# Prologue of a transformer layer: ScalarE, VectorE and cast orders changed, and the latent weight asked for at once

## The chip, the cores and the metric

The kernel runs on the 8 cores of one Trainium2 chip. Each core computes one of the 8 sequences of the batch, with its own copy of the program and no exchange with the others, so the cores differ only in how their transfers fare. A time is the device time of the slowest core in microseconds.

## The reference

One pre-norm layer on a sequence of 2048 tokens and 2048 features: attention with 16 heads of 128, whose keys and values come from a latent of 512, and then a feed-forward part with 8192 hidden features. The products are in bf16.

```python
xn = _layernorm(x)
q = _rmsnorm((xn @ wq).reshape(b, s, H, DK), q_norm_w)       # rope on the first 64 of 128
latent = xn @ w_kv_down                                      # 2048 -> 512
v = latent @ wv
k = _rmsnorm(concat([rope(latent @ w_k_rope), latent @ w_k_nope]), k_norm_w)
x = x + softmax(causal(q @ k.T / sqrt(DK))) @ v @ wo
h = _layernorm(x) @ W1.T
x = x + gelu(clip(round(h / 0.1), -32768, 32767) * 0.1) @ W2.T
```

## The kernel before

Every engine runs a program written out by hand; semaphores link them, and nothing reorders. The x of a core is cut into 16 **row blocks** x0 to x15 of 128 tokens (1 MB each, f32). The kernel has four parts: a **prologue** up to the first scores, an attention part of 294 slots (one score tile of 1024 columns on TensorE per slot, with projection pieces between), the rest of the output projection, and the feed-forward part. The last two are in steps of row blocks 15 down to 0 and of 128-column weight tiles.

In the prologue a row block c goes through these steps. SP loads it (`load_x`, L532) into one of four buffers `xa`, of which only two are used from block 12 on. VectorE takes its statistics (`stats`, L767 to L773), GpSimd raises the variance to the power -0.5 (`ln_pow`, L635), VectorE makes the shift (`shift`, L780), and ScalarE applies both (`apply`, L1061, 2.09 us). TensorE transposes the result in two halves (`ln_t`, L1155 and L1161). ScalarE copies the first half out of its bank (`first_half`, L1088) and VectorE the second (`ln_copy`, L785). Then come the matmuls: the **latent** product L (`lat_mm`, L1181, 64 matmuls of 128 columns against `wkv`), the **query** product Q of the first four heads (L1188, 16 matmuls of 512 columns against `wqa`), and for earlier blocks keys K (L1209) and values V (L1215). `evac` on ScalarE takes results out: `latT` (L1068) for L, `vt` (L1072) for V, and for Q and K a square `sqf` (L1079) and a copy `tok` (L1083). A Q tile is then reduced and turned on VectorE (`reduce_rope`, L821 to L839), GpSimd takes the root (`root`, L667), VectorE scales (`norm`, L846 and L848), TensorE transposes `tok` (`trans`, L1240), and VectorE takes that out (`t_out`, L869 for Q, L873 for K). All these transposes share bank 7, so each waits until the one before has been taken out (`s_TE`).

TensorE's order is: `ln_t` of blocks 0 to 3; L of blocks 0 to 3 together, a quarter of `wkv` at a time; Q of blocks 0 to 3 together, a quarter of `wqa` at a time, with `ln_t(4)` ahead of the last quarter. After that there is one **stage** s = c - 18 for each block c, from -14 (c = 4) to -3 (c = 15): L of c, `ln_t(c + 1)`, a `trans`, Q of c, a `trans`, K, V. Stages -2 and -1 hold what is left.

Transfers run on two kinds of queue. SP's queue carries x0 to x3 at once, then four small loads of norm weights (`qwc`, `kwc`, `qwb`, `kwb`, which VectorE's `tables` wait for on `d_sm`), then x4 once the last quarter of `wkv` is there. GpSimd's queue converts f32 to bf16 on the way: `wkv` and `wqa` in four pieces each, `wk`, `wv` (`load_cast`, L609), and the **casts** (`cast`, L615), 128 pieces of W1 and W2 that are read as f32 and written back to DRAM as bf16 for the feed-forward part. `CAST` says after which stage or slot the casts go out: two after each of the stages -13 to -4, three in eight slots up to slot 193, every sixth slot from 222 on, and 27 (`CAST_LEFT`) in the feed-forward part. A block x(c) that reuses a buffer is asked for when `apply` of the block before it in that buffer is done (`s_ln`).

## Time and profile before

| what | value |
|---|---|
| time, median of 3 runs | 2861.91 us (2860.28 to 2862.26) |
| time of the profiled execution | 2866.64 us |
| its span on the slowest core (core 4) | 2865.1 us |
| spans of the cores | 2851.1 to 2865.1 us |
| TensorE busy with matmuls | 2739.6 us, 96% of the span |
| VectorE, ScalarE, GpSimd busy | 953.9, 698.9, 409.0 us |
| granted TensorE clock, mean | 0.99 |

The profile is that of the slowest core. Its page says for each group of instructions how long they took and what ended the idle time ahead of them; the timeline has them in order of time; the chain of waits goes back from the last instruction to what released each step. The span is 1.5 us shorter than the time of the same execution. All times below count from the start of the span.

### The profile page before, as it was taken

The numbers are of one execution on the slowest core, as the hardware profiler recorded it, in microseconds if no ns is written. First come the engines' busy times: TensorE is split into PE (matmuls) and PEld (weight loads), VectorE is DVE, ScalarE is ACT, GpSimd is POOL, SyncE is SP. The second block draws the span as 40 slices with busy tenths as digits, with TensorE's granted clock in tenths as the row PEclk, the third lists the DMA queues.
The fourth block names the chain that finished last, engine by engine and source line by source line (L and its number), as shares of the span: only waits on it lengthen the run. The fifth ranks groups of instructions, "written<-read, shape, count | busy, mean of one in ns | idle before, by whom it ended". The sixth has DMA issues, their size and how long they took to land.

```text
span 2865.1 us, 46135 instructions; the slowest of 8 cores (2851.1 to 2865.1 us)
## 1 busy us (share of the span) xinstructions
PE 2739.6 (96%) x16384; PEld 1420.8 (50%) x16384; DVE 953.9 (33%) x2217; ACT 698.9 (24%) x885; POOL 409.0 (14%) x711
## 2 busy tenths in 40 slices
PE   4888999999899999999999999999999999999999
PEld 3555656656566444444444444444444444444444
DVE  3655575665635444331002331001332001332000
ACT  2445666666564111110000111000111000111000
POOL 1345464554600000000000000000000000000000
PEclk8999999999999999999999999999999999999999
DMA  9497755675942447999755445565445655445562
GB/s 208 90 133 111 105 90 97 93 115 90 141 118 81 169 156 187 239 201 209 237 184 166 151 154 173 190 196 169 154 149 167 198 183 179 153 155 168 179 197 89
DMA packets 114619, 445.63 MB, mean 156 GB/s; under 512 B 13792, under 2 KB 20192, under 8 KB 106208
## 3 DMA queue, kind: packets, MB, share of 16 engines
q1 hardware_dynamic: 90432, 335.72, 36.8%
q0 software_dynamic: 14752, 90.19, 21.9%
q10 hardware_dynamic: 9216, 16.78, 1.6%
q8 instruction: 141, 2.31, 0.3%
q14 instruction: 78, 0.64, 0.1%
HBM read 499.25 MB, written 100.66 MB: 209 GB/s over the span
## 4 chain that ended last, share of the span: by engine, by line
PE 88%; POOL 3%; DVE 2%; issue 2%; DMA 2%; DVEq 1%; ACT 1%; POOLq 0%; ACTq 0%; SPq 0%
PE b L1445 15%; PE sp L1445 15%; PE b L1417 15%; PE sp L1417 15%; PE b L1188 6%; PE sp L1397 5%; PE b L1312 3%; PE sp L1283 3%; PE b L1225 2%; POOL rs L667 1%; DMA xa<-x 1%; PE b L1181 1%; PE b L1240 1%; PE b L1215 1%; DVEq L822 1%
## 5 line engine op out<-in xcount | busy, mean ns | idle before, releaser
L1129 ACT ACTIVATE act<-t 128x512 bf16<-128x512 f32 x256 | 161.3, 630 | 1382.0 <-DVE t L1032 1382.0
L1445 PE MATMUL b<-wr,act 128*128 128x512 bf16 x2048 | 443.3, 379 | 0.0
L1445 PE MATMUL sp<-wr,act 128*128 128x512 bf16 x2048 | 443.3, 379 | 0.0
L1417 PE MATMUL sp<-ln2T,wr 128*128 128x512 bf16 x2048 | 442.5, 379 | 0.0
L1417 PE MATMUL b<-ln2T,wr 128*128 128x512 bf16 x2048 | 442.4, 379 | 0.0
L1116 ACT ACTIVATE pt<-sp,nb 128x1024 bf16<-128x1024 f32 (+2 forms) x288 | 306.6, 1068 | 219.2 <-PE sp L1283 202.4
L1445 PEld LDWEIGHTS b<-wr,act 128*128 128x128 bf16 x2048 | 200.4, 98 | 241.6
L1445 PEld LDWEIGHTS sp<-wr,act 128*128 128x128 bf16 x2048 | 200.4, 98 | 241.6
L1417 PEld LDWEIGHTS b<-ln2T,wr 128*128 128x128 bf16 x2048 | 200.4, 98 | 241.6
L1417 PEld LDWEIGHTS sp<-ln2T,wr 128*128 128x128 bf16 x2048 | 200.3, 98 | 241.4
L1312 PEld LDWEIGHTS b<-vt,pt 128*128 128x128 bf16 x2176 | 147.2, 98 | 76.1 <-issue 18.4
L1312 PE MATMUL b<-vt,pt 128*128 128x129 bf16 x2176 | 174.0, 221 | 11.4 <-DVE avt L897 11.2
L1027 DVE TENSOR_SCALAR t<-b 128x512 f32<-128x512 f32 x128 | 88.5, 692 | 278.4 <-PE b L1417 278.4
L1027 DVE TENSOR_SCALAR t<-sp 128x512 f32<-128x512 f32 x128 | 88.5, 692 | 275.9 <-PE sp L1417 275.9
L667 POOL TENSOR_TENSOR rs<-se,half 128x4 f32<-128x4 f32 x128 | 140.4, 1097 | 245.2 <-DVE se L823 245.2
L1049 DVE TENSOR_TENSOR xr<-sp,xr 128x512 f32<-128x512 f32 x32 | 22.1, 692 | 418.8 <-PE sp L1445 418.8
L1049 DVE TENSOR_TENSOR xr<-b,xr 128x512 f32<-128x512 f32 x32 | 22.1, 692 | 418.8 <-PE b L1445 418.8
L1188 PE MATMUL b<-wqa,lb 128*128 128x512 bf16 x640 | 157.6, 382 | 3.6 <-DVE vt L857 3.5
L1032 DVE TENSOR_SCALAR t<-t 128x512 f32<-128x512 f32 x256 | 109.3, 427 | 42.8 <-issue 42.6
L1283 PE MATMUL sp<-qT,kT 128*128 128x256 bf16 x768 | 120.7, 274 | 2.6 <-issue 2.6
L1240 PE MATMUL b<-ident,tok 128*128 128x128 bf16 x512 | 51.2, 224 | 46.8 <-DVE tok L848 22.6
L821 DVE TENSOR_REDUCE ss<-sqf 128x4 f32<-128x512 f32 x128 | 86.7, 678 | 22.7 <-ACT sqf L1079 22.3
(154 smaller groups left out, 2303.7 us busy)
## 6 DMA issues: line engine op xcount, KB each, us to landing
wr<-w1b SPq DMA_DIRECT2D x256, 512.0 KB, 3.3
wr<-w2b SPq DMA_DIRECT2D x256, 512.0 KB, 4.1
w1b<-w1p POOLq DMA_DIRECT2D x64, 512.0 KB, 7.2
w2b<-w2p POOLq DMA_DIRECT2D x64, 512.0 KB, 8.8
xa<-x SPq DMA_DIRECT2D x16, 1024.0 KB, 12.0
xd<-x SPq DMA_DIRECT2D x16, 1024.0 KB, 5.5
x2s<-xd SPq DMA_DIRECT2D x16, 1024.0 KB, 3.8
xr<-x2s SPq DMA_DIRECT2D x64, 256.0 KB, 4.9
```

The costliest lines, as they stand in the source:

```text
L667: g.tensor_tensor(rs[m % 4], se[m % 4], half, OP.pow).then_inc(s_rs, 1)
L821: v.tensor_reduce(ss[m % 4], sqf, axis=AX, op=OP.add).then_inc(s_sq, 1)
L1027: v.tensor_scalar(t1[k % 2], bank[4 * (tb % 2) + fc % 4], M32, -M32, OP.add, OP.add).then_inc(s_f1a, 1)
L1032: v.tensor_scalar(t2[k % 2], t1[k % 2], 32767.0, -32768.0, OP.min, OP.max).then_inc(s_f1b, 1)
L1116: s.activation(pt[n % 3][:, lo:hi], pair[n % 2][:, lo:hi], AF.Exp, bias=nb, scale=ROOT_DK).then_inc(s_exp, 1)
L1129: s.activation(act[:, fc, :], t2[fc % 2], AF.Gelu_apprx_tanh, scale=0.1).then_inc(s_gel, 1)
L1188: return t.matmul(bank[BANK[e]], lb[:, tc, dc, :], (wqb if g == 1 else wqa)[:, dc, :], start=(dc == 0), stop=(dc == 15))
L1283: mm = t.matmul(o[:, p * 256:p * 256 + 256], key, q_block(4 * g + hh, 2 * qq, 2), start=True, stop=True)
L1312: mm = t.matmul(bank[4][:, qc * 129:qc * 129 + 129], pt[n % 3][:, at:at + 128], vt[:, kt, hh, :], start=(first and qc == qcs[0]), stop=(fi ...
L1397: mm = t.matmul(bank[wi % 4], q_block(h, c, 1), wo_of(dq, h), start=(h == 0), stop=(h == 15))
L1417: mm = t.matmul(bank[4 * (tb % 2) + fc % 4], wt[:, dc * 128:(dc + 1) * 128], ln2T[:, dc, (3 - tb) * 512:(4 - tb) * 512], start=(dc == 0), ...
L1445: return t.matmul(bank[b0 + tcl], act[:, fc, tcl * 128:(tcl + 1) * 128], wt[:, fs * 512:(fs + 1) * 512], start=(fc == 0), stop=(fc == 63))
```

## The change

Six things are changed.

1. **`wkv` first.** GpSimd asks for the four pieces of `wkv` as its very first instructions, ahead of the constants, instead of after `ln_pow(0)`. SP asks for x0 and x1 at once, for x2 when piece 1 of `wkv` is there, and for x3 when piece 2 is; the small loads and x4 follow as before.
2. **TensorE, latent by pairs.** L of blocks 0 and 1 goes quarter by quarter after `ln_t(1)`; then `ln_t(2)`, L of 2, `ln_t(3)`, L of 3. `ln_t(4)` stands ahead of the third quarter of Q, not the fourth.
3. **ScalarE.** `first_half(3)` and the four `latT` evacuations no longer stand behind `apply(4)`.
4. **VectorE.** `stats(5)` and `shift(5)` go ahead of `ln_copy(4)`, `stats(6)` ahead of the first `reduce_rope`; the first two `t_out` go between the norms of the first four Q tiles. In stages -5 to -1 the copy and the first `t_out` go ahead of the reductions of the keys. From slot 0 on `norm` goes ahead of `t_out`, which changes something in 6 slots.
5. **GpSimd.** `ln_pow(4)` to `ln_pow(6)` go ahead of all four roots.
6. **Casts.** Fourteen instead of twenty in the prologue, none after stages -8, -7 and -4; every fourth slot instead of every sixth from 222 to 288; five more in the output projection after `ln2_pow(5)` to `(9)`; 19 instead of 27 in the feed-forward part.

```diff
-for _s in range(-13, -3):
+for _s in (-13, -12, -11, -10, -9, -6, -5):
     for _ in range(2):
...
-for _s in range(1, 270):
-    if (_s % 8 in (1, 4, 6) and _s < 194) or (_s >= 222 and _s % 6 == 0):
+for _s in range(1, 290):
+    if (_s % 8 in (1, 4, 6) and _s < 194) or (_s >= 222 and _s % 4 == 0):
...
-            for c in range(4):
+            load_x(0)
+            load_x(1)
+            for c in (2, 3):
+                sy.wait_ge(d_kv[c - 1], 16)
                 load_x(c)
...
+            for p in range(4):
+                load_cast(wkv[:, 4 * p:4 * p + 4, :], wkv_h[:, 4 * p:4 * p + 4, :], d_kv[p])
             g.iota(tb_pos, pattern=[[128, 16]], base=0, channel_multiplier=1,
...
             for i in range(NLN, 16):
                 ln2_pow(g, i)
-            for j, k in enumerate(CAST_LEFT):
+                if 5 <= i <= 9:
+                    cast(NCAST + i - 5)
+            for j, k in enumerate(CAST_LEFT[5:]):
...
+                evs = T_AT.get(s, [])
+                red = RED.get(s, [])
+                late = c + 3 >= 16
+                for m in red[:1]:
                     reduce_rope(m)
                     if ON_DVE[m]:
                         norm(m)
-                if 5 < c + 1 < 16:
+                if not late:
+                    for m in red[1:]:
+                        reduce_rope(m)
+                        if ON_DVE[m]:
+                            norm(m)
+                if c + 1 < 16:
                     ln_copy(c + 1)
-                evs = T_AT.get(s, [])
                 for kind, a, b in evs[:1]:
                     t_out(kind, a, b)
-                if c + 3 < 16:
+                if late:
+                    for m in red[1:]:
+                        reduce_rope(m)
...
             t.wait_ge(s_cst, 1)
-            for k in range(4):
-                ln_t(k)
+            ln_t(0)
+            ln_t(1)
             for p in range(4):
                 t.wait_ge(d_kv[p], 16)
-                for c in range(4):
+                for c in range(2):
...
+            for c in (2, 3):
+                ln_t(c)
+                t.wait_ge(s_lEa, c + 1)
+                t.wait_ge(s_lEb, c + 1)
+                for dc in range(16):
+                    mm = lat_mm(c, dc)
+                mm.then_inc(s_pj, 1)
             for p in range(4):
-                if p == 3:
+                if p == 2:
                     ln_t(4)
```

The order of the instructions at three places follows. First ScalarE at the start: `lna` is `apply` (with `xa_46` x0 or x4, `xa_47` x1 or x5 and so on), `lb` is `first_half`, `latT` the evacuation of a latent block. Before:

```order
L1061 ACTIVATE lna_118<-xa_48,nm_136,rr_134 128x2048
L1088 ACTIVATE lb<-sp 128x1024
L1061 ACTIVATE lna_119<-xa_49,nm_137,rr_135 128x2048
L1088 ACTIVATE lb<-sp 128x1024
L1061 ACTIVATE lna_118<-xa_46,nm_136,rr_134 128x2048
L1088 ACTIVATE lb<-sp 128x1024
L1068 ACTIVATE latT<-sp 128x4x128 x2
L1068 ACTIVATE latT<-b 128x4x128 x2
```

Now:

```order
L1108 ACTIVATE lb<-sp 128x1024 x2
L1088 ACTIVATE latT<-sp 128x4x128 x2
L1081 ACTIVATE lna_118<-xa_48,nm_136,rr_134 128x2048
L1108 ACTIVATE lb<-sp 128x1024
L1081 ACTIVATE lna_119<-xa_49,nm_137,rr_135 128x2048
L1108 ACTIVATE lb<-sp 128x1024
L1088 ACTIVATE latT<-b 128x4x128 x2
L1081 ACTIVATE lna_118<-xa_46,nm_136,rr_134 128x2048
```

The `lb` of block 3 stood behind the `lna` of x4 and now stands ahead of it, and so do all four `latT`.

Second, VectorE around the first `t_out` (`qT<-b,qwc`), after the norm of the second Q tile (`tok_121`). Before:

```order
L848 TENSOR_TENSOR tok_121<-tok_121,rs_147 128x4x96
L785 COPY lb<-sp 128x1024
L767 BN_STATS bn_128<-xa_48 128x6 x4
L769 BN_AGGR mv_130<-bn_128 128x2
L773 TENSOR_SCALAR ve_132<-mv_130 128x1
L821 TENSOR_REDUCE ss_140<-sqf 128x4
...
L848 TENSOR_TENSOR tok_122<-tok_122,rs_148 128x4x96
L821 TENSOR_REDUCE ss_141<-sqf 128x4
...
L848 TENSOR_TENSOR tok_123<-tok_123,rs_149 128x4x96
L780 SCALAR_TENSOR_TENSOR nm_136<-mv_130,rr_134 128x1
L869 TENSOR_SCALAR qT<-b,qwc 128x4x128
```

Now:

```order
L850 TENSOR_TENSOR tok_121<-tok_121,rs_147 128x4x96
L787 COPY lb<-sp 128x1024
L871 TENSOR_SCALAR qT<-b,qwc 128x4x128
L823 TENSOR_REDUCE ss_140<-sqf 128x4
...
L850 TENSOR_TENSOR tok_122<-tok_122,rs_148 128x4x96
L782 SCALAR_TENSOR_TENSOR nm_136<-mv_130,rr_134 128x1
L871 TENSOR_SCALAR qT<-b,qwc 128x4x128
```

The first `t_out` stood behind the statistics of x6 and two more norms and now stands right behind the second norm and a copy.

Third, GpSimd after stages -9 and -8 (`w1b<-w1p` are casts, `rr` is `ln_pow`, `rs` a root). Before:

```order
L635 TENSOR_TENSOR rr_134<-ve_132,half 128x1
L615 DMA w1b<-w1p 16x16384 x2
L667 TENSOR_TENSOR rs_148<-se_144,half 128x4
...
L635 TENSOR_TENSOR rr_135<-ve_133,half 128x1
L615 DMA w1b<-w1p 16x16384 x2
L667 TENSOR_TENSOR rs_146<-se_142,half 128x4
```

Now:

```order
L640 TENSOR_TENSOR rr_134<-ve_132,half 128x1
L618 DMA w1b<-w1p 16x16384 x2
L670 TENSOR_TENSOR rs_148<-se_144,half 128x4
...
L640 TENSOR_TENSOR rr_135<-ve_133,half 128x1
L670 TENSOR_TENSOR rs_146<-se_142,half 128x4
```

The pair of casts after stage -8 is gone; the pair after stage -7 goes in the same way.

## Rows read from the trace of the kernel before

**Rows 1.** Spans of the cores: us, mean granted TensorE clock.
```profile
core 1: 2851.1 us, clock 0.991
...
core 4: 2865.1 us, clock 0.988
```

**Rows 2.** A stretch: busy us (count) of PE, PEld, DVE, ACT, POOL; clock, DMA share, GB/s.
```profile
1100.00:1200.00 100.00, 100.00 (x477) 45.84 (x476) 33.49 (x60) 18.53 (x30) 4.96 (x10) 1.00 1.02 240
```

**Rows 3.** Waits of PE, 0 to 257 us: total us, times, longest.
```profile
PE b L1181 <- ACT lb L1088: 19.6, 1, 19.6
...
PE b L1240 <- DVE qT L869: 15.9, 4, 9.6
...
PE b L1240 <- DVE tok L848: 15.2, 3, 11.1
```

**Rows 4.** The chain that ended last: start us, us, what.
```profile
35.33 11.23 DMA xa<-x
...
171.86 20.55 DMA xa<-x
```

**Rows 5.** Timeline: start us, us, engine, line, operation [idle before <- releaser].
```profile
3.13 0.57 SPq L537 DMA_DIRECT2D qwc<-qw  x1
...
5.02 0.47 SPq L541 DMA_DIRECT2D kwb<-kwr  x1
...
10.42 2.34 POOL L609 DMA_DIRECT2D wkv<-wkvp  x4
...
20.27 0.54 POOL L609 DMA_DIRECT2D wv<-wvp  x1
...
46.65 2.47 DVE L767 BATCH_NORM_STATS2 bn<-xa 128x6 f32<-128x512 f32 x4 [5.16 <-DMA xa<-x]
...
51.35 2.09 ACT L1061 ACTIVATE lna<-xa,nm,rr 128x2048 bf16<-128x2048 f32 x1 [22.84 <-DVE nm L780]
...
54.61 1.86 PE L1181 MATMUL b<-lb,wkv 128*128 128x128 bf16 x16 [19.63 <-ACT lb L1088]
```

**Rows 6.** A stretch of the prologue, as in rows 2.
```profile
70.00:75.00 5.00, 5.00 (x25) 2.29 (x24) 0.00 (x0) 0.00 (x0) 0.00 (x0) 1.00 0.00 0
```

**Rows 7.** Timeline around the first transposes of query tiles.
```profile
81.68 1.03 PE L1188 MATMUL b<-wqa,lb 128*128 128x512 bf16 x4
...
86.31 0.57 ACT L1079 ACTIVATE sqf<-b 128x512 f32<-128x512 f32 x1
...
92.68 0.55 DVE L848 TENSOR_TENSOR tok<-tok,rs 128x384 bf16<-128x384 bf16 x1
...
103.75 0.58 PE L1240 MATMUL b<-ident,tok 128*128 128x128 bf16 x4 [9.61 <-DVE qT L869]
...
119.45 3.73 PE L1181 MATMUL sp<-lb,wkv 128*128 128x128 bf16 x64
```

**Rows 8.** Timeline around the load of row block 14.
```profile
164.21 1.09 POOL L615 DMA_DIRECT2D w1b<-w1p  x2
...
192.51 2.47 DVE L767 BATCH_NORM_STATS2 bn<-xa 128x6 f32<-128x512 f32 x4 [12.13 <-DMA xa<-x]
```

**Rows 9.** Timeline of PE, the later stages of the prologue.
```profile
200.79 5.61 PE L1188 MATMUL sp<-wqa,lb 128*128 128x512 bf16 x16
...
251.81 0.58 PE L1240 MATMUL b<-ident,tok 128*128 128x128 bf16 x4 [4.93 <-DVE qT L869]
```

**Rows 10.** DMA issues, 0 to 200 us: KB each, median us from issue to landing.
```profile
wv<-wvp POOLq DMA_DIRECT2D x1, 512.0 KB, 42.0
...
kwb<-kwr SPq DMA_DIRECT2D x1, 64.0 KB, 31.9
qwc<-qw SPq DMA_DIRECT2D x1, 0.5 KB, 19.5
```

**Rows 11.** The same part of the page, over the whole span.
```profile
xd<-x SPq DMA_DIRECT2D x16, 1024.0 KB, 5.5
```

**Rows 12.** Timeline of SP in the output projection.
```profile
951.77 0.33 SPq L557 DMA_DIRECT2D xd<-x  x1
```

More of the change, by code:

```diff
@@ L637, in gpsimd_prog @@
             ln_pow(0)
-            for p in range(4):
-                load_cast(wkv[:, 4 * p:4 * p + 4, :], wkv_h[:, 4 * p:4 * p + 4, :], d_kv[p])
             ln_pow(1)
@@ L682, in gpsimd_prog @@
             g.tensor_tensor(brt, bnd, posh, OP.pow).then_inc(s_brt, 1)
-            ln_pow(4)
-            ln_pow(5)
-            for m in RED_LATE[:2]:
-                root(m)
-            ln_pow(6)
-            for m in RED_LATE[2:]:
+            for k in range(4, 7):
+                ln_pow(k)
+            for m in RED_LATE:
                 root(m)
@@ L934, in shift2 @@
                                        OP.mult, OP.mult).then_inc(s_n2, 1)
-            for k in range(4):
+            for k in range(2):
                 stats(k)
                 shift(k)
-                if k >= 1:
-                    ln_copy(k - 1)
-            ln_copy(3)
+            ln_copy(0)
+            ln_copy(1)
+            for k in (2, 3):
+                stats(k)
+                shift(k)
+                ln_copy(k)
             tables()
@@ L945, in vector_prog @@
             shift(4)
-            ln_copy(4)
             stats(5)
             shift(5)
+            ln_copy(4)
+            stats(6)
             v.wait_ge(s_cst, 3)
-            for m in RED_LATE[:2]:
-                reduce_rope(m)
-                norm(m)
-            ln_copy(5)
-            stats(6)
-            for m in RED_LATE[2:]:
-                reduce_rope(m)
-                norm(m)
-            for s in range(-14, 0):
+            for j in range(4):
+                if j == 2:
+                    ln_copy(5)
+                    t_out(*T_AT[-14][0])
+                if j == 3:
+                    shift(6)
+                    t_out(*T_AT[-14][1])
+                reduce_rope(RED_LATE[j])
+                norm(RED_LATE[j])
+            stats(7)
+            for s in range(-13, 0):
                 c = s - P0
@@ L988, in vector_prog @@
                         wo_add(PROJ[e][2], bank[BANK[e]], (s_pj, e + 1))
+                for m in NORM.get(n, []):
+                    if ON_DVE[m]:
+                        norm(m)
                 for kind, x, y in T_AT.get(n, []):
@@ L993, in vector_prog @@
                         wo_stats(PROJ[e][2])
-                for m in NORM.get(n, []):
-                    if ON_DVE[m]:
-                        norm(m)
                 for m in RED.get(n, []):
@@ L1091, in scalar_prog @@
             apply(0)
-            for k in range(4):
-                apply(k + 1)
+            apply(1)
+            first_half(0)
+            first_half(1)
+            for e in ENDED[-15][:2]:
+                evac(e)
+            for k in (2, 3):
+                apply(k)
                 first_half(k)
-            for e in ENDED[-15][:4]:
+            for e in ENDED[-15][2:4]:
                 evac(e)
+            apply(4)
             first_half(4)
@@ L1317, in tensor_prog @@
             t.wait_ge(s_cst, 1)
-            for k in range(4):
-                ln_t(k)
+            ln_t(0)
+            ln_t(1)
             for p in range(4):
                 t.wait_ge(d_kv[p], 16)
-                for c in range(4):
+                for c in range(2):
                     if p == 0:
```

4 lines of the change are left out of this document (3 added, 1 removed).

## The prediction

> **What bounds the kernel now.** I read the spans of the cores first, then TensorE's waits, then the timeline of the prologue. The slowest core is core 4 with 2865.1 us, the fastest needs 2851.1 [rows 1]. From the output projection on TensorE has no idle time: in the stretch shown it is busy for 100 of 100 us while the transfer engines are busy too [rows 2]. What can be won lies in the prologue, up to the first scores at 257 us. There TensorE's longest waits are 19.6 us in one piece for a copy by ScalarE, 15.9 us in four for `t_out` on VectorE (one of 9.6) and 15.2 us in three for `norm` on VectorE (one of 11.1) [rows 3]. Whatever the prologue saves should reach the end whole, since all later work, the casts of attention included, is counted from slots.
>
> The 19.6 us: TensorE stops in the latent product until 54.61, when the first half of x3's transposes has been copied. ScalarE could have copied at 30, but `apply(4)` stands ahead in its program; this waits for x4, which is asked for when `wkv` is complete at 35.33 and lands 11.23 us later [rows 4]; statistics follow at 46.65 and `apply` at 51.35 [rows 5]. Transfers do not bound there: from 70 to 75 us they move nothing, while TensorE works off its backlog [rows 6].
>
> The 9.6 us: the second transposed Q tile waits for the first `t_out`, at 103.75 [rows 7], which stands behind three more norms and the statistics of x6. The 11.1 us: x14, asked for at 171.86, takes 20.55 us to land [rows 4], beside casts issued at 164.2 and after; VectorE stands still for 12.13 us in its program [rows 8], and TensorE restarts at 200.79 with the sixteen Q matmuls in 5.61 us [rows 9] instead of some 3.6.
>
> **The change part by part: when x4 lands.** Until x4, transfers decide. On GpSimd's queue ten pieces (`wkv`, `wqa`, `wk`, `wv`) are issued before 21 us and the last lands at 20.3 + 42.0 = 62.3; `wkv` is complete at 35.3, so the other six took 27.0, or 4.5 us each [rows 4, 5, 10]. On SP's queue the small loads land one per piece of the other queue: `qwc` at 3.1 + 19.5 = 22.6, `kwb`, three later, at 5.0 + 31.9 = 36.9, which is 4.8 us each [rows 5, 10]. Then x4 took 46.6 - 36.9 = 9.7.
>
> Now `wkv` is issued at 1.1 instead of 10.42 [rows 5]. Piece 0 may land at 10, piece 1 at 14.5, 2 at 19, 3 at 23.7; x1 lands near 13, x2 (asked for at 14.5) near 20, x3 (asked for at 19) near 25, `qwc` at 29, `kwb` 14.3 later at 43, and x4 9.7 later at 53. The quarters of `wqa` land from 28 to 42. Bounds for x4: 50 if x2 and x3 are served as if alone, 60 if each shares two pieces' time. So x4 lands some 6 us later than before, and the question is what hides that.
>
> **TensorE up to Q.** The constants wait for four issues, 2.34 us [rows 5], so statistics begin near 8.7 instead of 6.7. Two blocks are transposed by 23. L of 0 and 1 is 128 matmuls: at the lower clock 16 took 1.86 us (116 ns each) [rows 5], at the higher 64 took 3.73 (58 ns each) [rows 7]. Some 40 at the lower and the rest at the higher clock make 9.7 us, to 33. ScalarE evacuates and applies x2, `ln_t(2)` follows at 36, L of 2 ends at 41, L of 3 at 46. The first half of Q, 32 matmuls of 512 columns at 216 ns (four start every 0.86 us), ends at 53. Then `ln_t(4)` stands in the way: x4 at 53, and, as before from 46.6 to 53.4, 6.9 us until `apply(4)` is done: 59.9. A new wait of 6.8 us, with the other half of Q queued behind. `ln_t(4)` and the second half, partly at the lower clock, take 9 us, to 69; before, the last four matmuls of Q ended at 82.7 [rows 7]. The statistics of x5 and x6 (landed near 57 and 60) now stand ahead of that, so ScalarE's first square is at 66.3 rather than 86.31 [rows 7].
>
> **To stage -12.** From the first square to the end of the second norm were 6.9 us (86.31 to 93.23) [rows 7], and stay so: it is done at 73.2, a copy and `t_out` end at 74.5. TensorE has L of 4, `ln_t(5)`, a transpose and Q of 4 first and comes to the second transpose at 77.2, so the wait of 9.6 is gone: 77.4 against 103.75. It doesn't all stay. VectorE's next work is two more tiles at 3.1 us, the statistics of x7, a Q and a K tile; the third `t_out` comes at 91 where TensorE wants it at 87.5, and the fourth costs 2.4 more. Stage -12 begins at 96.0 instead of 119.45 [rows 7]: **23.4 us**. If x4 lands at 60 it is 16, if at 50 it is 26, below which TensorE's own arrival at 53 binds.
>
> **x14.** No cast follows stages -8 and -7, so x14 meets only the end of the pair issued at 164.21 [rows 8]. Its load takes 20.55 us among casts [rows 4]; a row block in the output projection takes 5.5 [rows 11]. Six us beside casts do a third of it, the rest takes about 3, so 9 to 10 us in all. VectorE wants it 8.5 us after the request (192.51 - 12.13 - 171.86). Of the 11.1 us, one stays; the 2 us of matmuls at the lower clock [rows 9] go as well: **12 us**, from 4 (casts of -9 drag it to 17 us) to 13.
>
> **The last stages.** The second transposes of stages -3 and -2 wait for a `t_out` that stood behind two or three reductions, the longest 4.93 us [rows 9]. Now the K tile's root on GpSimd comes next, about 3 us earlier; with 1.2 in stage -3 this is **4 us**, from 1 to 6. The 6 swaps in attention and ScalarE's unchanged part there I put at nothing, plus or minus 2, since each moves a norm past one copy.
>
> **The casts moved later.** Slots 222 to 288 take 17 casts instead of 8, and five follow in the output projection. What queues behind them are the loads of `xd` on the other queue. They land in 5.5 us [rows 11]. The one issued at 951.77 [rows 12] is for a row block that begins near 981, since a block's four tiles of 16 matmuls at 216 ns and its transposes take 14.7 us and three buffers rotate: 29 us of cover, more than the 20.55 that x14 took among casts. Cost nothing; without that cover, the landing beyond 29 us, once a block.
>
> The sum on core 4 is 23.4 + 12 + 4 = 39.4. The slowest core of eight need not gain as much: core 1 ends 14.0 us ahead of core 4 [rows 1], so luck with transfers and waits spreads the cores, and another may be last when core 4 has lost its stall. I take off 3 for that, by choice: 36.4. The profiled execution took 2866.64 for its span of 2865.1 and lies 4.7 above the median of 2861.91. So an execution like it would take 2830.2, and the median is forecast at **2825.5, say 2826**.
>
> **A rule weighed.** The six pieces after `wkv` took 4.5 us each although x4 and x5 moved beside them [rows 4, 5, 10]; x seemed to ride along. The Trainium skill, "DMA: Bandwidth & Descriptors", section "Issuing engines are not separate DMA queues", says that loads issued from different engines run on the same 16 DMA engines and interleave, so that spreading them saves only issue time. By that rule asking early moves no byte sooner, which is rival (a); the trace speaks for half of it, since the small loads did wait for the pieces.
>
> **Rivals.** (a) *A fixed rate in bytes.* By 35.3 us four blocks and four pieces of 1 MB (f32 read) had landed, 4.3 us per MB. If that rate holds, x4 comes after four blocks, ten pieces and itself, 15 MB: at 64 us. It costs 11 more than my sum: 2837. For it: no transfer idles before the last piece, only after, as from 70 us on [rows 6]. Against: by 62.3 sixteen MB had landed, 3.8 per MB, which gives 50 to 58 for 13 to 15 MB. (b) *x14 is still late*, since two casts in flight suffice: only 4 of the 12 us come: 2834; with an x4 at 62 too, 2843. (c) *x4 early and the slow cores gain fully*: 2817. (d) *No net change*: the wait goes but `ln_t(4)` ahead of the third quarter and a VectorE that is now behind in every stage take it back. It needs VectorE to hold TensorE up for 3 us in all twelve stages, where now from 119.45 on most stages run without a wait: 2862. (e) *Slower*: the denser casts push the `xd` loads beyond the 29 us of cover [rows 12]. From there each us counts per block; a landing at 40 us over the five blocks with a cast costs 55, less 36 won: 2881. Against it, the 20.55 us is the worst of a denser time.
>
> **How the numbers follow.** Forecast, 2818 to 2833: 0.62. (a) 0.14, (b) 0.10, (c) 0.06, (d) 0.04, (e) 0.04. The range leaves out (d), (e) and what lies outside (b)'s worst and (c): 2815 to 2844. A difference within 0.2%, 5.7 us, is what a measurement of this kernel can't tell from none. Faster 0.92, same 0.04, slower 0.04.
>
> **What would show it.** TensorE has no wait of 19.6 us for L1181's copy, but one of about 7 before `ln_t(4)`, near 53 to 60; the second Q transpose is at 77; stage -12 begins near 96; VectorE waits under 2 us for x14; the first scores are near 218 to 222; from there to the end the distance is the same as before within 3 us. The forecast fails if x4 lands past 60, if the statistics of x14 wait over 5 us, or if TensorE idles in the output projection.

## The result, and the profile after the change

The median is 2845.16 us (4 runs, 2840.94 to 2848.91) where the kernel before needs 2862.09 in the same session (4 runs). The ratio is 0.994 with a 95% interval of 0.9922 to 0.9958: faster by 16.9 us. The forecast was 2826, with a range up to 2844. The direction is right, the gain less than half of the 36.4 forecast, and the time lies 1.2 us outside the range. The profiled execution took 2848.91 us and is the slowest of the four. Some executions show a lower granted clock on the cores of one die and are longer; the medians, spans and gains from here on leave such executions out, and where a profile has such a die its cores are left out.

Against [rows 1], the spans of the cores after the change:

```profile
core 4: 2847.4 us, clock 0.990
core 5: 2831.2 us, clock 0.994
```

Core 4 is last again, with a span shorter by 17.7 us. The mean of the eight spans fell from 2859.0 to 2837.4.

Against [rows 3], what TensorE waited for on core 4 from 0 to 231 us (total us, times, longest):

```profile
PE sp L1181 <- ACT lna L1081: 26.3, 3, 15.4
...
PE b L1266 <- POOL tok L678: 6.3, 4, 3.3
PE b L1266 <- DVE qT L871: 5.2, 2, 4.0
```

The piece of 19.6 us and the one of 11.1 are gone. The 15.4 is the first block, which nothing precedes. The other two of the first row are 5.3 us ahead of `ln_t(2)` and 5.6 us ahead of `ln_t(4)`. The second row is new: TensorE waits four times for a key tile that GpSimd norms.

Against [rows 4], the transfers on the chain that ended last (start, us):

```profile
3.31 22.68 DMA wkv<-wkvp
26.12 31.26 DMA xa<-x
```

`wkv` is complete at 26.0 us, x4 lands at 57.4. The load of x14 has left the chain.

Against [rows 5] and [rows 7], the timeline of the front on core 4:

```profile
29.81 2.47 DVE L769 BATCH_NORM_STATS2 bn<-xa 128x6 f32<-128x512 f32 x4 [5.28 <-DMA xa<-x]
...
38.92 0.69 DVE L787 COPY lb<-sp 128x1024 bf16<-128x1024 bf16 x1 [4.47 <-PE sp L1187]
39.53 2.46 DVE L769 BATCH_NORM_STATS2 bn<-xa 128x6 f32<-128x512 f32 x4
39.76 6.56 PE L1207 MATMUL b<-lb,wkv 128*128 128x128 bf16 x64 [0.94 <-DVE lb L787]
...
48.23 3.73 PE L1207 MATMUL b<-lb,wkv 128*128 128x128 bf16 x64 [0.94 <-DVE lb L787]
...
57.47 2.47 DVE L769 BATCH_NORM_STATS2 bn<-xa 128x6 f32<-128x512 f32 x4 [0.25 <-DMA xa<-x]
...
64.52 1.01 PE L1181 MATMUL sp<-ident,lna 128*128 128x128 bf16 x8 [5.64 <-ACT lna L1081]
...
72.46 0.60 ACT L1099 ACTIVATE sqf<-b 128x512 f32<-128x512 f32 x1 [3.83 <-PE b L1214]
...
82.94 0.39 PE L1266 MATMUL b<-ident,tok 128*128 128x128 bf16 x4
...
97.18 0.59 PE L1266 MATMUL b<-ident,tok 128*128 128x128 bf16 x4 [3.99 <-DVE qT L871]
...
103.24 0.97 PE L1207 MATMUL sp<-lb,wkv 128*128 128x128 bf16 x10
```

x2 lands at 29.8. L of 2 runs from 39.76 to 46.3 (the lower clock), L of 3 from 48.23 to 52.0. x4's statistics begin at 57.47, `ln_t(4)` at 64.52, the second transpose is at 82.94 and stage -12 begins at 103.24, where it began at 119.45.

Against [rows 8] and [rows 10], x14, asked for at 166.22 (KB, us to landing):

```profile
xa<-x SPq DMA_DIRECT2D x1, 1024.0 KB, 4.8
```

VectorE does not wait for it on this core. Against [rows 9], TensorE in the last stages:

```profile
188.38 0.38 PE L1266 MATMUL b<-ident,tok 128*128 128x128 bf16 x4 [1.07 <-POOL tok L678]
...
200.79 0.38 PE L1266 MATMUL b<-ident,tok 128*128 128x128 bf16 x4 [1.18 <-POOL tok L678]
...
206.67 3.74 PE L1207 MATMUL b<-lb,wkv 128*128 128x128 bf16 x64
...
226.50 0.49 PE L1266 MATMUL b<-ident,tok 128*128 128x128 bf16 x4 [3.29 <-POOL tok L678]
...
231.22 0.60 PE L1309 MATMUL sp<-qT,kT 128*128 128x256 bf16 x4
```

The wait of 4.93 us for `t_out` is gone, and waits for the key tiles stand in its place, up to 3.29 us.

Where the 17.7 us of core 4 come from, by the distance of a landmark from its place before: 16.2 at the start of stage -12 (119.45 to 103.24), 29.2 at the latent product of x13 (208.18 to 179.00), 24.5 at that of x15 (231.18 to 206.67), 25.7 at the first scores (256.89 to 231.22), 17.7 at the end. So the front won 16.2, x14 13.0, the last stages lost 3.5, and 8.0 were lost behind the first scores.

Core 4 is one core of one execution. The means over the eight cores of the two profiles are 119.1 and 102.2 us at the start of stage -12, 202.2 and 176.4 at the latent product of x13, 252.5 and 228.3 at the first scores. By them the front won 16.9, the stages up to x13 8.9, the last stages lost 1.6 and the rest 2.6, which leaves 21.6.

Most of core 4's 8.0 is one place:

```profile
774.82 0.49 PE L1309 MATMUL sp<-lb,kT 128*128 128x256 bf16 x3
779.41 0.27 PE L1309 MATMUL sp<-lb,kT 128*128 128x256 bf16 x1 [4.10 <-issue]
779.54 1.01 PE L1338 MATMUL b<-vt,pt 128*128 128x129 bf16 x8
```

TensorE stands still for 4.10 us within one group of four score matmuls (L1309; L1338 are the **weigh** matmuls, which multiply the weights `pt` by the values), and waits for nothing that the profile shows. The same stretches in the windows (columns as in [rows 2]):

```profile
776.00:777.00 1.00, 0.00 (x0) 0.00 (x0) 0.00 (x0) 0.00 (x0) 0.00 (x0) 1.00 1.92 369
...
780.00:782.00 2.00, 2.00 (x19) 1.82 (x17) 0.00 (x0) 1.50 (x2) 0.00 (x0) 0.50 1.46 360
```

No engine is busy while the transfers run, and for some two us afterwards the granted clock is 0.50, the lower level (1.2 GHz); 8 weigh matmuls then take 1.01 us instead of the 0.62 of the groups before the stop. That is about 5.6 us together: the weigh matmuls that began at 790.69 us before the change begin 25.0 us earlier now, those that began at 809.43 only 19.4 us earlier.

### The profile page after: what moved, and what is told of

Read it like the earlier page. It is cut to its first block, busy times and chain, and to the rows that moved or that the text cites. A ratio compares the mean times of both kernels' runs of the same rounds, so it can differ in the third digit from the quotient of the medians.

```text
span 2847.4 us, 45840 instructions; the slowest of 8 cores (2831.2 to 2847.4 us)
## 1 busy us (share of the span) xinstructions
PE 2724.8 (96%) x16095; PEld 1421.2 (50%) x16384; DVE 953.9 (34%) x2217; ACT 699.5 (25%) x885; POOL 409.8 (14%) x711
## 3 DMA queue, kind: packets, MB, share of 16 engines
q1 hardware_dynamic: 90432, 335.72, 36.4%
## 4 chain that ended last, share of the span: by engine, by line
PE 88%; issue 3%; POOL 3%; DVE 2%; DMA 2%; DVEq 1%; ACT 1%; POOLq 0%; ACTq 0%; SPq 0%
PE b L1478 15%; PE sp L1478 15%; PE b L1450 15%; PE sp L1450 15%; PE b L1214 6%; PE sp L1430 5%; PE b L1338 3%; PE sp L1309 3%; PE b L1251 2%; POOL rs L670 1%; PE b L1241 1%; DMA xa<-x 1%; DVEq L824 1%; PE b L1266 1%; PE b L1235 1%
## 5 line engine op out<-in xcount | busy, mean ns | idle before, releaser
L1338 PEld LDWEIGHTS b<-vt,pt 128*128 128x128 bf16 x2176 | 147.6, 98 | 79.7 <-issue 21.9
L1338 PE MATMUL b<-vt,pt 128*128 128x129 bf16 x2176 | 174.4, 222 | 11.6 <-DVE avt L899 11.1
L1214 PE MATMUL b<-wqa,lb 128*128 128x512 bf16 x599 | 151.3, 384 | 6.0 <-DVE vt L859 3.5
L1309 PE MATMUL sp<-qT,kT 128*128 128x256 bf16 x768 | 120.4, 274 | 1.5 <-issue 1.5
L823 DVE TENSOR_REDUCE ss<-sqf 128x4 f32<-128x512 f32 x128 | 86.7, 678 | 21.6 <-ACT sqf L1099 21.4
L1214 PEld LDWEIGHTS b<-wqa,lb 128*128 128x128 bf16 x640 | 60.9, 99 | 59.6 <-issue 8.3
```

Source lines behind the costliest of these rows:

```text
L823: v.tensor_reduce(ss[m % 4], sqf, axis=AX, op=OP.add).then_inc(s_sq, 1)
L1214: return t.matmul(bank[BANK[e]], lb[:, tc, dc, :], (wqb if g == 1 else wqa)[:, dc, :], start=(dc == 0), stop=(dc == 15))
L1309: mm = t.matmul(o[:, p * 256:p * 256 + 256], key, q_block(4 * g + hh, 2 * qq, 2), start=True, stop=True)
L1338: mm = t.matmul(bank[4][:, qc * 129:qc * 129 + 129], pt[n % 3][:, at:at + 128], vt[:, kt, hh, :], start=(first and qc == qcs[0]), stop=(fi ...
```

## The experiments

One number is finer than the median of the slowest core: the mean span over the eight cores and over the executions of one session, less that of the kernel before on the same chip. The table has it as "mean core gains"; the standard error of each mean is 0.2 to 0.9 us, so differences under some 2 us between two rows are weak. "First scores" is the mean over the cores of the profiled execution; before the change it is 252.5 us.

| kernel | median us | ratio to before (95%) | mean core gains | first scores |
|---|---|---|---|---|
| the change, first session | 2845.2 | 0.9940 (0.9922-0.9958) | - | 228.3 |
| after_again | 2843.1 | 0.9936 (0.9916-0.9957) | 21.8 | 227.3 |
| late_undone | 2839.8 | 0.9913 (0.9895-0.9932) | 23.9 | 223.8 (cores 4 to 7) |
| casts_alone | 2854.5 | 0.9967 (0.9955-0.9980) | 7.7 | 242.4 |
| casts_sparse | 2843.5 | 0.9924 (0.9911-0.9937) | 22.2 | 226.6 |
| loads_undone | 2840.7 | 0.9898 (0.9855-0.9941) | 22.5 | 224.5 |
| smalls_act | 2843.1 | 0.9905 (0.9868-0.9942) | 22.2 | 225.2 |
| smalls_early | 2843.4 | 0.9909 (0.9875-0.9943) | 19.2 | 228.5 |
| lnt4_late | 2839.2 | 0.9903 (0.9868-0.9938) | 23.9 | 223.9 |
| act_alone | 2840.5 | 0.9922 (0.9906-0.9938) | 22.4 | 228.7 |
| dve_ahead | 2837.2 | 0.9907 (0.9891-0.9923) | 24.2 | 222.6 |
| late_lnt4 | 2835.7 | 0.9900 (0.9885-0.9916) | 27.8 | 220.9 |
| front_four_late | 2834.1 | 0.9895 (0.9879-0.9911) | 28.8 | 217.9 |
| act_casts | 2833.8 | 0.9886 (0.9871-0.9902) | 30.0 | 221.5 |
| front_four_tail | 2838.2 | 0.9898 (0.9883-0.9913) | 30.1 | 220.5 |

The last two ran on a chip on which the kernel before is 3 us slower too, so their ratios and gains are to be compared, not their us.

**after_again.** The changed kernel, unchanged.

> The changed kernel once more, on the same chip as the three runs beside it. Theory (the gain on a core is 24 us up to the first scores, and what is lost behind them is lost where TensorE waits for its own instructions, by chance of the core): the time is again 16 to 19 us below the kernel before, the gain at the first scores is 21 to 29 us on all cores, but the cores that lose over 3 us behind them are others than 1, 3 and 4. Rival (the denser casts cost the same time at the same places in every execution): cores 1, 3 and 4 lose 8 to 10 us behind the first scores again, in the same slots.

Spans 2832.1 to 2842.0. From the first scores to the end the cores need 2605.6 to 2615.8 us, core 4 the most again. Waits for "issue" of over 1 us behind the first scores: 5.0 us on core 4, 5.0 on core 6, 2.4 on core 3, 2.0 on core 7, 1.6 on core 0, none on 1, 2 and 5. So it is partly as the theory says: the size changes with the core and the execution (4.1 us became 1.6 on core 4, while core 6 now has 3.6). The places do not change: they lie near 275, 345, 553 and 770 us in most profiles of this study, and three of them in that of the kernel before, shifted by what was won ahead of them. Core 1, which had lost 10 us behind the first scores, has no such stop there now, yet it needs 2609.4 us for that way where it needed 2602.5 in the kernel before. So the stops are a part of what is lost behind the first scores, not all of it.

**late_undone.**

```
-                late = c + 3 >= 16
+                late = False
...
-                else:
+                elif c + 3 < 16:
                     stats(c + 3)
```

> The changed kernel with one part undone: in the last three stages with a key pair VectorE reduces all tiles first and evicts the first transpose afterwards, as the kernel before does. Theory (the early eviction delays the key reductions, so the key tile is normed late by GpSimd and TensorE waits for it three times, 1 us each, and once 3.3 us before the first scores): the first scores come 3 to 5 us earlier than in the changed kernel, and the time is 3 to 5 us less. Rival, the prediction's own step (the early eviction wins 4 us): the first scores come 4 us later and the time is 4 us more.

2839.8 us against 2843.1, and 2.1 us more gain on the mean core, where 3 to 5 were expected. TensorE's timeline on core 6:

```profile
200.12 3.74 PE L1207 MATMUL b<-lb,wkv 128*128 128x128 bf16 x64
...
208.54 0.38 PE L1266 MATMUL b<-ident,tok 128*128 128x128 bf16 x4 [1.00 <-DVE qT L871]
...
220.58 0.59 PE L1266 MATMUL b<-ident,tok 128*128 128x128 bf16 x4 [4.93 <-DVE qT L871]
...
225.69 0.60 PE L1309 MATMUL sp<-qT,kT 128*128 128x256 bf16 x4
```

The old wait of 4.93 us is back and the kernel is faster: from x13's latent product to x15's it now takes 23.0 us (177.1 to 200.1) as before the change, against 27.7 in the changed kernel; from there to the first scores 25.6 against 24.6. So the early eviction wins 1.0 and costs 4.7 (core 6 here against core 4 there). The prediction's +4 had the wrong sign.

**casts_alone.** The kernel before with the cast plan of the change.

```
-for _s in range(-13, -3):
+for _s in (-13, -12, -11, -10, -9, -6, -5):
...
-    ... or (_s >= 222 and _s % 6 == 0):
+    ... or (_s >= 222 and _s % 4 == 0):
...
-            for j, k in enumerate(CAST_LEFT):
+                if 5 <= i <= 9:
+                    cast(NCAST + i - 5)
+            for j, k in enumerate(CAST_LEFT[5:]):
```

> The kernel before with the new cast plan alone (none after stages -8, -7 and -4, 17 instead of 8 from slot 222 on, five in the output projection); loads and orders of the engines as before. Theory: x14 lands in 9 to 10 us instead of 20.6, VectorE waits under 2 us for it, and the time is 12 to 14 us less than the kernel before. Rival 1 (the casts between stages -13 and -9 suffice to drag x14): 4 us less. Rival 2 (the later casts cost what is missing behind the first scores): the first scores come 13 us earlier but the time is only 5 to 8 us less.

The first scores come 10.1 us earlier and the mean core gains 7.7; the median is 9.9 us lower, where 12 to 14 were expected. x14 (asked for near 171.4 on core 4) lands in 7.0 us. The theory's size was too high, and rival 1 (4 us) falls. 2.4 us are lost behind the first scores, less than rival 2 had.

**casts_sparse.**

```
-    ... or (_s >= 222 and _s % 4 == 0):
+    ... or (_s >= 222 and _s % 6 == 0):
```

> The changed kernel with 12 instead of 17 casts from slot 222 on (every sixth slot, up to 288). Theory (behind the first scores time is lost where TensorE waits for its instructions, and the casts make such a wait longer but do not decide whether it comes): within 2 us of the changed kernel. Rival (the denser casts after slot 222 are the cause of the 6 us that core 4 lost between 771 and 785): 4 to 6 us less than the changed kernel, with no wait over 1 us there on any core.

2843.5 us and 22.2 on the mean core against 21.8: no difference. Core 4 still stands still for 2.7 us at 776.8. The density of the casts there does not decide it.

**loads_undone.** The loads as before, all else as in the change.

```
-            load_x(0)
-            load_x(1)
-            for c in (2, 3):
-                sy.wait_ge(d_kv[c - 1], 16)
+            for c in range(4):
                 load_x(c)
...
-            for p in range(4):
-                load_cast(wkv[:, 4 * p:4 * p + 4, :], wkv_h[:, 4 * p:4 * p + 4, :], d_kv[p])
             g.iota(tb_pos, pattern=[[128, 16]], base=0, channel_multiplier=1,
...
             ln_pow(0)
+            for p in range(4):
+                load_cast(wkv[:, 4 * p:4 * p + 4, :], wkv_h[:, 4 * p:4 * p + 4, :], d_kv[p])
```

> The changed kernel with the loads as in the kernel before (x0 to x3 at once, then the small loads; wkv from about 10 us on, ahead of wqa), the new engine orders and the new cast plan kept. Theory (x4 binds in the changed kernel, and the new order of the loads lands it at 57 instead of 47 us): x4 lands near 47, the last quarter of wqa near 53; the latent products of x0 and x1 end near 38, TensorE has no wait over 2 us for x4, the four Q tiles end near 64 to 68 instead of 74.8, and the time is 3 to 8 us less than the changed kernel. Rival (the early wkv is what wins the time): the latent products end 6 to 8 us later, Q with them, and the time is 4 to 8 us more than the changed kernel.

x4 lands at 46.5 on core 4 as expected, but its statistics begin at 56.34, no earlier than with x4 at 57.4. The mean core gains 22.5 and the first scores are at 224.5. The new order of the loads wins nothing, and the theory that x4 binds falls as well: something holds x4 up that is not its transfer.

**smalls_act.** The four small loads moved from SP's program to the head of ScalarE's (two of the four shown).

```
-            sy.dma_start(out=qwc, in_=qw_h).then_inc(d_sm, 16)
-            sy.dma_start(out=kwc, in_=kw_h).then_inc(d_sm, 16)
...
         def scalar_prog(s):
+            s.dma_start(out=qwc, in_=qw_h).then_inc(d_sm, 16)
+            s.dma_start(out=kwc, in_=kw_h).then_inc(d_sm, 16)
```

> The changed kernel with the four small loads (qwc, kwc, qwb, kwb) issued by ScalarE at the start instead of by SP between x3 and x4. Theory (on SP's queue the four small loads take 15 to 20 us between x3 and x4, each waiting its turn beside a large piece): kwb lands before 25 us, x4 lands at 42 to 48 instead of 57.4, the wait of TensorE before ln_t(4) (5.6 us) is gone, the four Q tiles end near 66 to 69 instead of 74.8, and the time is 5 to 8 us less than the changed kernel. Rival (the transfer engines are full up to 57 us, so that x4 only changes places with the pieces of wqa): x4 lands at 52 or later, wqa later by as much, and the time is the changed kernel's within 2 us.

x4, asked for near 29.5, needs 16.5 us instead of 31.3 and lands at 46; the small loads had cost SP's queue 15 us. In part x4 only changes places, as the rival says: a piece of `wqa` takes 24.6 us to land instead of 19.7 (median), and x2 lands at 33.5 instead of 29.8. The time does not follow (22.2 against 21.8). VectorE's timeline on core 4 tells why:

```profile
43.27 2.46 DVE L763 BATCH_NORM_STATS2 bn<-xa 128x6 f32<-128x512 f32 x4
...
51.14 0.69 DVE L781 COPY lb<-sp 128x1024 bf16<-128x1024 bf16 x1 [3.66 <-PE sp L1187]
51.75 0.28 DVE L786 COPY sk<-tb_s 128x256 f32<-128x256 f32 x1
...
56.84 2.47 DVE L763 BATCH_NORM_STATS2 bn<-xa 128x6 f32<-128x512 f32 x4
```

These are x3's statistics, x3's copy, the first of the tables, and x4's statistics. x4 had been there for some 11 us: VectorE waits for x3's transposes first, then makes the tables. In the changed kernel x3's copy was at 47.40, 3.7 us earlier, but the tables then waited for `kwb`, the last of the small loads:

```profile
52.78 0.29 DVE L796 TENSOR_SCALAR ck<-tb_a 128x256 f32<-128x256 f32 x1 [4.16 <-DMA kwb<-kwr]
```

Here that wait is gone and x2 is late instead, and the two nearly cancel. That VectorE comes to x4 near 57 us in both kernels is therefore in part chance.

**smalls_early.** The same four loads on SP's queue, ahead of x2 and x3.

```
             load_x(1)
-            for c in (2, 3):
-                sy.wait_ge(d_kv[c - 1], 16)
-                load_x(c)
             sy.dma_start(out=qwc, in_=qw_h).then_inc(d_sm, 16)
             sy.dma_start(out=kwc, in_=kw_h).then_inc(d_sm, 16)
...
+            for c in (2, 3):
+                sy.wait_ge(d_kv[c - 1], 16)
+                load_x(c)
```

> The changed kernel with the four small loads issued on SP's queue behind x0 and x1, ahead of x2 and x3. Theory (each small load holds SP's queue for the time of a large piece, 4 to 5 us): x4 still lands near 57, but x2 and x3 land 10 us later (near 40 and 46), and the time is 3 to 8 us more than the changed kernel. Rival (small loads cost the queue nothing, bytes alone count): x2 at 30, x4 at 57, kwb near 25, the time the changed kernel's within 2 us.

x2 lands at 37.6, x3 at 44.3 and x4 at 49.5, and the mean core gains 2.6 us less than in the changed kernel; the median is the same. The theory holds for x2 and x3, not for x4. VectorE comes to x4 at 60.91. In this front x2's landing costs, x4's doesn't.

**lnt4_late.**

```
-                if p == 2:
+                if p == 3:
                     ln_t(4)
```

> The changed kernel with ln_t(4) back behind the third quarter of Q, as before, instead of behind the second. Theory (TensorE waits 5.6 us for x4 ahead of ln_t(4) with 14 us of Q queued behind it): the third quarter, 3.5 us at the higher clock, fills the wait, ln_t(4) starts at 64.5 all the same, Q ends 3 to 4 us earlier, and the time is 2 to 4 us less. Rival (x4's chain on VectorE and ScalarE and the later tiles bind, not TensorE): the time is the same within 1.5 us, since the first square of Q moves but the latent product of x4 does not.

2839.2 us, and 2.1 us more gain on the mean core. Stage -12 begins at 99.0 in the mean of the cores instead of 102.2. On core 4 the latent product of x4 begins at 67.26 instead of 74.79, and TensorE has no wait for x4.

**act_alone.** The kernel before with one edit in ScalarE's program:

```
             apply(0)
-            for k in range(4):
+            for k in range(3):
                 apply(k + 1)
                 first_half(k)
+            first_half(3)
             for e in ENDED[-15][:4]:
                 evac(e)
+            apply(4)
             first_half(4)
```

> The kernel before with one edit: ScalarE copies the first half of x3 and evicts the four latent products before it applies x4. Loads, casts, VectorE and TensorE as before. Theory (the wait of 19.6 us came from ScalarE's order alone, and neither the loads nor the pairs were needed): the latent products end near 39, Q near 60 instead of 82.7, and the time is 12 to 18 us less than the kernel before, as much as the loads and all new orders of the changed kernel win together. Rival (without the new order on VectorE the first eviction of a transpose still stands behind four norms, so that most is taken back): 3 to 8 us less.

2840.5 us; the mean core gains 22.4, as much as the whole change. TensorE on core 4:

```profile
43.31 1.95 PE L1183 MATMUL b<-lb,wkv 128*128 128x128 bf16 x32
...
59.80 3.74 PE L1183 MATMUL b<-lb,wkv 128*128 128x128 bf16 x64
...
81.01 0.58 PE L1242 MATMUL b<-ident,tok 128*128 128x128 bf16 x4 [9.62 <-DVE qT L869]
```

The four latent products end at 45.1, not 39, since all but the first start only when x3 is copied; Q ends near 59.8. The wait of 9.6 us that stood at 103.75 [rows 7] stands at 81.01 as it was. Stage -12 begins at 96.74, 22.7 us earlier than before (97.4 and 21.7 in the mean of the cores).

**dve_ahead.** On top of smalls_act, VectorE's order in the front:

```
             ln_copy(1)
-            for k in (2, 3):
-                stats(k)
-                shift(k)
-                ln_copy(k)
             tables()
+            stats(2)
+            shift(2)
+            stats(3)
+            ln_copy(2)
+            shift(3)
+            stats(4)
+            ln_copy(3)
+            shift(4)
             exp_bias()
-            stats(4)
-            shift(4)
             stats(5)
```

> The changed kernel with the small loads on ScalarE's queue, as in the run smalls_act, and VectorE's order changed as well: the tables ahead of x2, the statistics of x3 and x4 ahead of the copies of x2 and x3. Theory (the small loads brought x4 to 46 us and nothing was won, because VectorE takes each block's copy, and the tables, ahead of the next block's statistics): x4's statistics start near 46 instead of 56.8, no wait for ln_t(4), the four Q tiles end near 68 instead of 71.7, and the time is 2 to 4 us less than smalls_act. Rival (x2, now at 33 us, binds): within 1 us of smalls_act.

x4's statistics begin at 46.24, nobody waits for `ln_t(4)`, Q ends at 70.6, and the mean core gains 24.2: 2.0 more than smalls_act. That is the lower end of the theory. With VectorE's order out of the way, an earlier x4 is worth something.

**late_lnt4.** The edits of late_undone and lnt4_late together.

> The changed kernel with two parts undone together: VectorE's order in the last stages and the place of ln_t(4), here behind the third quarter of Q. Theory (each wins its own wait, 3.3 and 2 us on the mean core, at different places): 5 us less than the changed kernel, first scores at 219 to 222 us. Rival (the one takes the other's place): 3 us less.

2835.7 us, and the mean core gains 27.8, 6.0 more than in the changed kernel. The first scores are at 220.9, 6.4 earlier, where the parts alone gave 3.5 and 3.4. They add up; that the end shows 6.0 where the parts gave 4.2 is within the errors of four means.

**front_four_late.** Loads, TensorE's front and VectorE's front (as far as `shift(5)`) and last stages as before the change; ScalarE as in act_alone; the rest as in the change. In TensorE's program:

```
-            ln_t(0)
-            ln_t(1)
+            for k in range(4):
+                ln_t(k)
             for p in range(4):
                 t.wait_ge(d_kv[p], 16)
-                for c in range(2):
+                for c in range(4):
```

> The changed kernel with the front undone but for ScalarE: loads as before, the four blocks transposed one behind the other and their latent products together in four quarters, ln_t(4) behind the third quarter of Q; ScalarE applies x4 only behind the copy of x3 and the four evictions; cast plan and VectorE's order from stage -14 on as in the changed kernel, that of the last stages as before. Theory (in the changed kernel each block of the second pair costs a chain of 9.8 us over VectorE, ScalarE and TensorE that the old front doesn't have): the latent products end near 39, Q near 60 instead of 74.8, stage -12 begins 8 to 13 us earlier than in the changed kernel, and the time is 10 to 16 us less. Rival (the earlier Q only waits longer for VectorE): 3 to 5 us less, what the last stages give.

Stage -12 begins at 94.6 on core 4, 8.6 earlier than in the changed kernel, and the mean core gains 28.8, 7.0 more. That is between the two expectations. But this kernel also has both edits of late_lnt4, which alone give 6.0. What the early `wkv`, the pairs and VectorE's order ahead of x5 cost is the difference between these two runs: 4.2 us at stage -12 in the mean of the cores (99.2 against 95.0), 3.0 at the first scores, and 1.0 at the end, no more than the errors.

**act_casts.** act_alone and casts_alone together, nothing else of the change.

> The kernel before with ScalarE's order as in act_alone and the cast plan of the changed kernel; loads, TensorE, VectorE as before. Theory (the two parts won at different places and add up; first scores 23.5 us earlier by the one, 10 us by the other): first scores near 219 us, 2828 to 2832 us, so 10 to 14 us less than the whole change, whose loads, pairs and VectorE orders take that back. Rival (VectorE's early eviction of the transposes is needed once Q ends at 60: 9.6 us of wait remain): first scores at 224 or later, 2836 us or more.

The mean core gains 30.0, where the sum of the two parts is 22.4 + 7.7 = 30.1. They add up. The ratio, 0.9886 (0.9871 to 0.9902), lies wholly below that of the changed kernel; with 2833.8 us on this chip it beats both kernels. The first scores are at 221.5, between the two expectations. The wait that the rival names is there, 9.62 us ahead of the second transpose at 82.45 on core 4, but it costs little: front_four_late, where it is 0.34 us, begins stage -12 only 2.8 us earlier (95.0 against 97.8 in the mean), since TensorE then waits 4.83 us for the next `t_out` instead, and at the end it gains no more (28.8, on the other chip). No run shows that the new orders of VectorE and GpSimd win anything at the end.

**front_four_tail.** front_four_late with casts from slot 222 on in every sixth slot and none in the output projection.

> The kernel front_four_late with 12 instead of 17 casts from slot 222 on and none in the output projection (their 29 left come after the first FFN tile, as before). Theory (the casts moved later cost the 2 to 3 us by which the way from the first scores to the end has grown): the same first scores as front_four_late (218 us), from there to the end 2 to 3 us less, and 2831 to 2832 us. Rival (what is lost there comes from the earlier start of attention itself, whatever the casts): within 1 us of front_four_late.

The mean core gains 30.1 against 28.8, each against the kernel before on its own chip: no clear difference. From the first scores to the end it takes 2610.3 us, with the later casts 2609.1. Taking the later casts back returns nothing there. That the earlier start of attention costs it, as the rival has it, was not tried.

## Why the prediction missed, point by point

On core 4 three terms missed by about the same amount: the front (7.2 us), the last stages (7.5) and the way behind the first scores (8.0). In the mean of the cores the front missed most, by 6.5.

**The front, 23.4 us: measured 16.2.** The step that failed is "ScalarE evacuates and applies x2, `ln_t(2)` follows at 36, L of 2 ends at 41, L of 3 at 46". It ends at 52.0. `ln_t(2)` begins at 36.95, 1 us after the forecast, and the other 5 us are lost behind it. Three things differ. x2 was taken to land at 20 and landed at 29.8: it was asked for at 18.3 instead of 14.5, since piece 1 of `wkv` came later, and took 11.5 us beside the pieces. x3's statistics stand behind x2's copy in VectorE's program, and so the second pair costs a chain of 9.7 us per block (29.81, 39.53), where the forecast has 5. And L of 2 ran at the lower clock, 6.56 us instead of 3.73, after TensorE had waited 5.3 us. The first pair of products ended at 31.7, where 33 was forecast.

The step behind it failed more deeply: "Until x4, transfers decide ... If x4 lands at 60 it is 16, if at 50 it is 26". x4 landed at 57.4, inside the bounds, at 15 MB by 57.4 us, or 3.8 us per MB, near the second of the two rates under rival (a) (62.3 / 16 is 3.9). But at 46 it gives the same time (loads_undone, smalls_act). In this order of VectorE's program x4's landing had no slope: VectorE came to x4 at 57.2 in the changed kernel, at 56.34 and 56.84 in those two, and at 60.91 in smalls_early, each time behind x3's copy and the tables. What moved it were the landings of x2 and `kwb`. The forecast has `kwb` at 43, and it landed at 52.7; it does not ask who waits for it.

And the prediction priced loads, pairs and ScalarE's order as one thing and never asked what each gives alone. The wait of 19.6 us [rows 3] had one cause, which the text names: `apply(4)` ahead of the copy of x3. Moving that alone wins 22.7 at stage -12 on core 4 and 21.7 in the mean of the cores. With the rest of the front it is 16.2 and 16.9, so the rest takes 6.5 and 4.8 back. `ln_t(4)` ahead of the third quarter costs 3.2 of that by lnt4_late, and the early `wkv`, the pairs and VectorE's front cost 4.2 by late_lnt4 and front_four_late; the new order from stage -14 on wins some 2.8. At the end of the kernel only the place of `ln_t(4)` is clear of the errors: 2.1 alone, and 3.9 on top of late_undone (27.8 against 23.9).

**The wait before `ln_t(4)`: 6.8 forecast, 5.64 measured**, from 58.9 to 64.5 instead of 53 to 59.9. Right. What was missing is what it costs: with the third quarter ahead of it, it costs nothing, and the mean core gains 2.1 (lnt4_late).

**The second transpose and VectorE behind it.** From the first square (72.46) to the second transpose it took 10.5 us; forecast 66.3 to 77.4, 11.1. Right in length, late by what came before.

**x14, 12 us: measured 13.0** on core 4 between stage -12 and x13, 8.9 there in the mean of the cores, and 10.1 at the first scores in casts_alone. The load took 4.8 us instead of 9 to 10, and VectorE's wait is gone. Right in cause and, for core 4, in size.

**The last stages, +4: measured -3.5.** The sign failed. "Now the K tile's root on GpSimd comes next, about 3 us earlier" looked at the query tile that is evicted and not at the key tile whose reduction now stands behind it and behind whose norm TensorE waits 3.29 us. late_undone shows it: 4.7 lost, 1.0 won. In the mean of the cores the last stages lost 1.6.

**Attention and casts, 0 within 3: measured -2.6 on the mean core** (2606.5 to 2609.1 from the first scores to the end), and -8.0 on core 4, of which 5.6 are the stop at 775. So the bound held for the mean and not for the core that set the profiled time. act_alone, with the early front and the old cast plan, lies at 2604.8, casts_alone at 2608.0, the variants with both at 2605.7 to 2610.3. What the 2 to 3 us are is open: casts_sparse and front_four_tail exclude the number of casts from slot 222 on and those of the projection, and nothing was tried on the slots before.

**The spread of the cores, -3.** Over all executions the slowest core lies 5.8 us over the mean before and 6.8 after. It cost 1.

**The rivals.** (a) foresaw x4 at 64 and 2837, and (b) foresaw x14 late; neither happened. (d) foresaw VectorE behind in all stages, which it is in the first only (3.99 and 1.25 us at 97 and 101). (e) asked for landings of `xd` beyond 29 us. The median over the span did rise from the 5.5 of [rows 11]:

```profile
xd<-x SPq DMA_DIRECT2D x16, 1024.0 KB, 8.5
```

TensorE has no wait for one in the output projection. The case that came true was none of them. On core 4, against the forecast sum of 39.4, the front gave 7.2 less, x14 1.0 more, the last stages 7.5 less and the way behind the first scores 8.0 less, which leaves the 17.7.

The Trainium skill, "DMA: Bandwidth & Descriptors", section "Issuing engines are not separate DMA queues", says that loads of different issuing engines run on the same 16 engines and interleave, so that spreading them saves only issue time. For the sum of bytes the runs agree: 15 MB take 57.4 us now and 16 MB took 62.3 before, 3.8 and 3.9 us per MB. For a single load they don't: the same four small loads issued by ScalarE bring x4 from 57.4 to 46 us, and the pieces of `wqa` later by 4.9. That fits with the loads of one issuing engine taking turns behind each other while those of another go on; smalls_early fits too, since the small loads ahead of x2 put it from 29.8 to 37.6.

## What to carry to other kernels

A wait of 20 us that hangs on one instruction's place in one engine's program is first tried with that one place changed: here it gave all that a rebuilt front gave, and a part of what was rebuilt took some of it back. Before a term is hung on a landing, follow the consumer's program backwards: if it comes to the data later than the data comes, an earlier landing wins nothing. And when an eviction is moved ahead of a reduction, price both tiles, the one that is now early and the one that is now late.

## What the runs showed of the hardware that was not expected

TensorE stops for 1 to 4.1 us with no semaphore behind it at fixed places of its program: near 142, 275, 345, 553 and 770 us in the changed kernel, and at places that correspond in the kernel before (147, 307, 579, 797) and in the variants. In one execution a place catches some cores and not others. In the stop at 775 the traffic of two "instruction" queues shows up between 774 and 780 us:

```profile
q8 instruction: 1, 0.02, 1.8%
q14 instruction: 1, 0.01, 1.0%
```

That fits with a piece of TensorE's program arriving behind other transfers, but no run changed this traffic by itself, so it is not shown. The stop of 4.10 us was followed by the lower clock for about two us; stop and clock together cost 5.6 us.

Four loads of 0.5 to 64 KB ahead of a block in one engine's queue delay it by 15 us while another engine's queue is full: x4 took 31.3 us from issue to landing behind them and 16.5 without, though it was asked for at 26.1 in the one and at 29.5 in the other.
